# Four graph-attention layers in one launch: input layout, full-precision projections in layers 3 and 4, scaled softmax weights, a new plan of orders and banks

## What was changed

The host lays out x, adj and the weights so that each partition's data is one run; w1t is no longer loaded but made by 8 TensorE transposes and two copies, and b1 is loaded as one row and spread by a matmul. The 13 warm-up matmuls become 6. In layers D and E the norm is only max(x - mean, 0), made on VectorE from the mean alone; 1/std is applied after the projection, as the scale of the copy out of PSUM, and the projection is one fp32 matmul per chunk instead of three fp32r passes, with no high and low parts of the features and of w3 and w4. Layer C's normalisation moves from GpSimd to VectorE. The softmax weights of C, D and E are multiplied by 1/sum before they are turned (C and E on VectorE, D on GpSimd), and the ELU reads the product's bank directly. Layer 1's leaky ReLU becomes one ScalarE Prelu with one VectorE maximum over four heads. Bank table, semaphore groups and all five orders are new.

```diff
-WARM_UP = 13
+WARM_UP = 6
 ... (BANK, GROUPS: all new)
-                sp.dma_start(res[0][:, p, :, :], x_v[p]).then_inc(sem(f"x_in{p}"), 16)
+                sp.dma_start(res[0][:, p, :, :], x[:, p * G:(p + 1) * G, :]).then_inc(sem(f"x_in{p}"), 16)
             load_x(0)
-            load(w1_in.rearrange("k (c t) n -> k c (t n)", t=2), w1.rearrange("(c k) n -> k c n", k=P), "w1_in")
-            load(w1t_in[:, :, :], w1t.rearrange("(h f) k -> f h k", f=HF), "w1t_in")
+            load(w1_in[:, :, :], w1, "w1_in")
+            load(wl_in[:, :, :], wl, "wl_in")
+            load(alt_in[:, :, :], alt, "wl_in")
             load_x(1)
...
+            def turn_w1(half, after=None):
+                for hh in range(HALF_HEADS):
+                    for c in range(KC):
+                        ins = nc.tensor.transpose(cols(bank(f"w1T{half}"), hh * KC + c, P),
+                                                  w1_in[:, c * 2 + half, hh * HF:(hh + 1) * HF], ident[:, :])
+            def spread_b1(after=None):
+                mm(bank("bb1"), ones_row[:, :], b1_row[:, :], True, True).then_inc(sem("bb1"), 1)
...
             def values(X, u, after=None):
-                w = w3_s if X == "D" else w4_s
-                pe.wait_ge(*done(f"lo{LAYER[X]}", u))
-                features_times(g, p, w, bank(f"w{X}", u)[:, 0:DIM + 2]).then_inc(sem(f"w{X}"), 1)
+                w = w3_in if X == "D" else w4_in
+                pe.wait_ge(*done(f"rl{LAYER[X]}", u))
+                for c in range(KC):
+                    ins = mm(bank(f"w{X}", u)[:, 0:DIM + 2], hTf[:, p, g, c, :], w[:, c, :], c == 0, c == KC - 1)
...
             def copy_values(X, u):
-                nc.scalar.activation(val[:, p, g, :], bank(f"w{X}", u)[:, 0:DIM + 2], ACT.Copy).then_inc(sem(f"wc{X}"), 1)
+                act.wait_ge(*done(f"pow{LAYER[X]}", u))
+                n = DIM if X == "D" else DIM + 2
+                nc.scalar.activation(val[:, p, g, 0:n], bank(f"w{X}", u)[:, 0:n], ACT.Copy, bias=1.0 if X == "D" else 0.0,
+                                     scale=rstd[:, p, g:g + 1]).then_inc(sem(f"wc{X}"), 1)
-            def above_zero(X, u):
-                nc.scalar.activation(pos(p, g), bank(f"o{X}", u)[:, 0:DIM], ACT.Relu, scale=rden[:, p, g:g + 1])
             def elu_exp(X, u):
-                nc.scalar.activation(elu(p, g), bank(f"o{X}", u)[:, 0:DIM], ACT.Exp, scale=rden[:, p, g:g + 1])
+                nc.scalar.activation(elu(p, g), bank(f"o{X}", u)[:, 0:DIM], ACT.Exp, bias=0.0 if X == "E" else -1.0)
...
+            def above_mean(k, u):
+                nc.vector.tensor_scalar(norm[:, p, g, :], res[k][:, p, g, :], mv[:, p, g, 0:1], 0.0,
+                                        ALU.subtract, ALU.max).then_inc(sem(f"norm{k}"), 1)
             def maximum0(u):
-                for h in range(HEADS):
-                    ins = leaky_and_maximum(attn0(g, p)[:, h, :], cols(bank("z", u), h), SLOPE_L0, nmax0[:, p, g, h:h + 1])
+                nc.vector.tensor_reduce(nmax0[:, p, g, :], attn0(g, p), AX.X, ALU.max, negate=True).then_inc(sem("mx"), 1)
-            def low_h(k, u):       # k = 0, 2, 3
+            def low_h0(u):         # k = 0 alone
+            def score_values(u):
+                nc.vector.tensor_scalar(val[:, p, g, DIM:DIM + 2], bank("wD", u)[:, DIM:DIM + 2], rstd[:, p, g:g + 1], None, ALU.mult)
+            def over_sum(X, u):
+                nc.vector.tensor_scalar(prob(p, g), prob(p, g), rden[:, p, g:g + 1], None, ALU.mult).then_inc(sem(f"ps{X}"), 1)
-            def elu_sum(X, u):
-                nc.vector.scalar_tensor_tensor(out=new, in0=elu(p, g), scalar=1.0, in1=new, op0=ALU.min, op1=ALU.add)
+            def elu_above(X, u):   # C and D; GpSimd adds it to the residual
+                nc.vector.scalar_tensor_tensor(out=above(p, g), in0=elu(p, g), scalar=1.0, in1=bank(f"o{X}", u)[:, 0:DIM],
+                                               op0=ALU.min, op1=ALU.max).then_inc(sem(f"m{X}"), 1)
+            def positive_e(u):     # E: both on VectorE
+                nc.vector.scalar_tensor_tensor(out=res[4][:, p, g, :], in0=bank("oE", u)[:, 0:DIM], scalar=0.0,
+                                               in1=res[3][:, p, g, :], op0=ALU.max, op1=ALU.add).then_inc(sem("mE"), 1)
+            def negative_e(u):
+                nc.vector.scalar_tensor_tensor(out=new, in0=elu(p, g), scalar=1.0, in1=new, op0=ALU.min, op1=ALU.add)
 ... (the lists of steps of all engines: all new)
```

More of the change, by code:

```diff
@@ new lines, in _ @@
+            values0(1, 3, after=("az", 0))
+            turn_norm(0, 4, after=("lo0", 2))
+            scores0(2, after=("az", 1))
+            turn_weights0(0, after=("lo0", 3))
+            scores0(3, after=("t1c", 0))
+            turn_norm(0, 5, after=("xbl", 2))
+            bilinear_whole(after=("xbr", 2))
+            values0(0, 4, after=("xbl", 3))
+            values0(1, 4, after=("xbr", 3))
+            values0(1, 5, after=("az", 2))
+            values0(0, 5, after=("lo0", 4))
+            turn_norm(0, 6, after=("pc", 0))
@@ new lines, in _ @@
+            turn_norm(0, 7, after=("az", 3))
+            scores0(4, after=("lo0", 5))
+            turn_weights0(1, after=("xbl", 4))
+            attend0(0, after=("ml", 0))
+            values0(0, 6, after=("xbr", 4))
+            scores0(5, after=("xbl", 5))
+            values0(0, 7, after=("xbr", 5))
+            values0(1, 6, after=("lo0", 6))
+            values0(1, 7, after=("lo0", 7))
+            turn_weights0(2, after=("az", 4))
+            scores0(6, after=("xbl", 6))
+            scores0(7, after=("eu", 0))
@@ new lines, in _ @@
+            attend0(1, after=("xbl", 7))
+            sum_w2(after=("xbr", 6))
+            turn_weights0(3, after=("az", 5))
+            turn_weights0(4, after=("xbr", 7))
+            attend0(2, after=("pc", 1))
+            attend0(3, after=("pc", 2))
+            values_b(0, after=("eu", 1))
+            turn_weights0(5, after=("az", 6))
+            values_b(1, after=("b2s", 0))
+            attend0(4, after=("pc", 3))
+            attend0(5, after=("az", 7))
+            turn_weights0(6, after=("eu", 2))
@@ new lines, in _ @@
+            turn_weights("B", 2, after=("pcB", 1))
+            attend("B", 1, after=("eu", 6))
+            bilinear_bias(after=("pc", 7))
+            attend("B", 2, after=("mxB", 2))
+            values_b(4, after=("xn", 3))
+            turn_weights("B", 3, after=("rsB", 0))
+            values_b(5, after=("pcB", 2))
+            attend("B", 3, after=("eu", 7))
+            scores("B", 4, after=("mxB", 3))
+            turn_norm_whole(0, after=("rsB", 1))
+            scores("B", 5, after=("cc", 0))
@@ new lines, in _ @@
+            attend("B", 6, after=("gc", 1))
+            attend("C", 0, after=("rl1", 2))
+            attend("B", 7, after=("pcB", 6))
+            attend("C", 1, after=("pcB", 7))
+            scores_c(3, after=("vb", 2))
+            queries(2, after=("pcC", 0))
+            turn_weights("C", 2, after=("pcC", 1))
+            values_c(3, after=("exC", 2))
+            values_c(4, after=("rsB", 6))
+            turn_norm(2, 0, after=("mC", 0))
+            attend("C", 2, after=("rsB", 7))
+            scores_c(4, after=("mC", 1))
@@ new lines, in _ @@
+            values("D", 0, after=("exC", 3))
+            turn_weights("C", 3, after=("gc", 2))
+            turn_norm(2, 1, after=("pcC", 2))
+            turn_norm_whole(3, after=("vb", 3))
+            scores("D", 0, after=("vb", 4))
+            attend("C", 3, after=("rl2", 0))
+            values("D", 1, after=("mC", 2))
+            turn_norm(2, 2, after=("exC", 4))
+            turn_weights("C", 4, after=("pcC", 3))
+            scores_c(5, after=("wcD", 0))
+            scores("D", 1, after=("rl2", 1))
@@ new lines, in _ @@
+            values_c(5, after=("rl1", 3))
+            queries(3, after=("mxD", 0))
+            attend("C", 4, after=("mC", 3))
+            values("D", 2, after=("rl2", 2))
+            scores_c(6, after=("wcD", 1))
+            turn_weights("D", 0, after=("pcC", 4))
+            turn_weights("C", 5, after=("exC", 5))
+            turn_norm(2, 3, after=("mxD", 1))
+            scores("D", 2, after=("vb", 5))
+            turn_weights("D", 1, after=("gc", 3))
+            values_c(6, after=("mC", 4))
@@ new lines, in _ @@
+            attend("C", 5, after=("wcD", 2))
+            attend("D", 0, after=("pcD", 0))
+            values("D", 3, after=("pcC", 5))
+            turn_norm(2, 4, after=("rl2", 3))
+            turn_weights("C", 6, after=("pcD", 1))
+            scores_c(7, after=("mxD", 2))
+            scores("D", 3, after=("exC", 6))
+            attend("D", 1, after=("vb", 6))
+            values_c(7, after=("mC", 5))
+            attend("C", 6, after=("mD", 0))
+            values("D", 4, after=("rl2", 4))
@@ new lines, in _ @@
+            turn_weights("C", 7, after=("pcC", 6))
+            turn_weights("D", 2, after=("wcD", 3))
+            turn_norm(2, 5, after=("exC", 7))
```

(172 more changed lines are left out.)

1395 lines of the change are left out of this document (574 added, 821 removed), and 23 rows, old and new, of tables (BANK, GROUPS).

## The program it belongs to

```python
h = relu(layernorm(x)); x = x + L0(adj, h)   # layer 1 (4 heads of 128) and layer B (1 head)
h = relu(layernorm(x)); x = x + L1(h, adj)   # layer C, bilinear scores
h = relu(layernorm(x)); x = x + L2(h, adj)   # layer D, keeps the 16 largest weights
h = relu(layernorm(x)); x = x + L3(h, adj)   # layer E

def L2(h, adj):                                # L3: slope 0.1, no top_k
    Wh = h @ W
    e = leaky_relu((Wh @ a1)[:, :, None] + (Wh @ a2)[:, None, :], 0.2)
    attention = softmax(where(adj > 0, e, NEG_INF), axis=2)
    kth = top_k(attention, 16)[0][:, :, -1:]
    attention = where(attention < kth, 0.0, attention)
    return elu(attention @ Wh)
```

## Baseline

| | before |
|---|---|
| median of 3 runs | 141.26 us (139.71 to 141.89) |
| profiled execution: span of the slowest core (core 6) | 138.4 us |
| spans of the 8 cores | 135.3 to 138.4 us |
| PE busy | 119.6 us (86%) |
| VectorE busy | 107.7 us (78%) |
| ScalarE busy | 97.5 us (70%) |
| GpSimd busy | 85.8 us (62%) |
| chain that ended last | PE 33%, DVE 21%, POOL 13%, SPq 10%, DMA 9%, ACT 6% |
| DMA | 6815 packets, 7.00 MB; 6416 packets under 2 KB |

### Its profile

How to read it: one execution, slowest core, us unless ns; L and a number is a source line. 1 busy time by engine, 2 the same in 40 slices (tenths; PEclk the granted TensorE clock), 3 DMA queues, 4 the chain that set the end, 5 groups by cost and what they waited for, 6 DMA issues and landing times.

```text
span 138.4 us, 3018 instructions; the slowest of 8 cores (135.3 to 138.4 us)
## 1 busy us (share of the span) xinstructions
PE 119.6 (86%) x829; PEld 106.4 (77%) x829; DVE 107.7 (78%) x491; ACT 97.5 (70%) x342; POOL 85.8 (62%) x120
## 2 busy tenths in 40 slices
PE   6949999649999799999999999988988897897940
PEld 5639989529999687999999999988968673595620
DVE  1358479198899998996888759598999999987342
ACT  3032148635899849889916865777898899999990
POOL 3504207083780568898499597659876649995270
PEclk9985699986999999999999999999999999999996
DMA  3999887100000000000000000000000000011113
GB/s 85 209 319 255 245 314 214 32 2 0 2 0 5 2 0 0 0 7 0 0 0 5 0 2 7 0 0 0 0 0 5 2 0 2 0 38 43 38 62 127
DMA packets 6815, 7.00 MB, mean 51 GB/s; under 512 B 784, under 2 KB 6416, under 8 KB 6672
## 3 DMA queue, kind: packets, MB, share of 16 engines
q1 hardware_dynamic: 6384, 6.82, 17.0%
q10 hardware_dynamic: 416, 0.01, 0.2%
HBM read 5.77 MB, written 1.05 MB: 49 GB/s over the span
## 4 chain that ended last, share of the span: by engine, by line
PE 33%; DVE 21%; POOL 13%; SPq 10%; DMA 9%; ACT 6%; issue 5%; ACTq 1%; DVEq 0%; POOLq 0%
PE ps L507 26%; DMA res<-in_x 9%; SPq L283 8%; POOL res L386 6%; DVE scratch L1306 5%; POOL norm L358 4%; POOL rstd L351 3%; DVE work L1413 2%; ACT work L1055 2%; DVE res L1521 2%; DVE work L1294 2%; PE ps L693 1%; DVE split L1438 1%; PE ps L605 1%; PE ps L593 1%
## 5 line engine op out<-in xcount | busy, mean ns | idle before, releaser
L507 PE MATMUL ps<-w_s,split 128*128 128x258 f32 (+1 forms) x288 | 43.6, 301 | 1.0 <-DVE split L1438 0.5
L507 PEld LDWEIGHTS ps<-w_s,split 128*128 128x128 f32 x288 | 38.4, 198 | 2.6 <-issue 2.2
L351 POOL TENSOR_TENSOR rstd<-vare,minus_half 128x1 f32<-128x1 f32 x32 | 19.6, 620 | 18.6 <-DVE vare L1387 18.4
L386 POOL TENSOR_TENSOR res<-res,work 128x256 f32<-128x256 f32 x24 | 17.8, 744 | 9.4 <-ACT work L1055 9.3
L358 POOL TENSOR_SCALAR norm<-res,nmean,rstd 128x256 f32<-128x256 f32 x32 | 19.4, 611 | 0.8
L507 PE MATMUL ps<-val,work 128*128 128x256 f32 x64 | 19.4, 394 | 0.6 <-DVE val L1294 0.4
L1377 DVE BATCH_NORM_STATS2 stats<-res 128x6 f32<-128x256 f32 x32 | 12.9, 416 | 5.9 <-DMA res<-in_x 5.7
L365 POOL TENSOR_TENSOR work<-work,rden 128x512 f32<-128x512 f32 x8 | 8.4, 1052 | 13.3 <-DVE rden L1425 13.3
L1521 DVE SCALAR_TENSOR_TENSOR res<-work,res 128x256 f32<-128x256 f32 x24 | 11.9, 506 | 4.4 <-POOL res L386 3.2
L1413 DVE CUSTOM_DVE_ANT_0 work<-ps,work 128x128 f32<-128x128 f32 x56 | 13.7, 281 | 1.9 <-ACT work L1020 1.3
L1001 ACT ACTIVATE work<-work,nmax 128x128 f32<-128x128 f32 x32 | 12.4, 395 | 1.5 <-DVE nmax L1413 1.4
(11 more groups left out here) (98 smaller groups left out, 286.1 us busy)
## 6 DMA issues: line engine op xcount, KB each, us to landing
res<-in_x SPq DMA_DIRECT2D x4, 256.0 KB, 8.5
w_in<-in_w SPq DMA_DIRECT2D x2, 512.0 KB, 9.0
rows_s<-in_rows SPq DMA_DIRECT2D x1, 1024.0 KB, 12.7
out<-res SPq DMA_DIRECT2D x8, 128.0 KB, 1.8
w1t_in<-in_w1t SPq DMA_DIRECT2D x1, 512.0 KB, 7.2
adj_s<-in_adj SPq DMA_DIRECT2D x1, 512.0 KB, 8.6
w_in<-in_w SPq DMA_DIRECT2D x2, 256.0 KB, 12.6
b_s<-in_b SPq DMA_DIRECT2D x1, 256.0 KB, 11.4
```

The lines of the kernel that those rows point to most:

```text
L351: nc.gpsimd.tensor_tensor(rstd[:, p, g:g + 1], vare[:, p, g:g + 1], minus_half[:, :], ALU.pow)\
L386: nc.gpsimd.tensor_tensor(res[k + 1][:, p, g, :], res[k][:, p, g, :], pos(p, g), ALU.add)\
L507: return nc.tensor.matmul(out_, lhsT, rhs, start=start, stop=stop)
```

## On the chip

The kernel now needs 3.6% less time.

The kernel after took 135.42 us (median of 4 runs, 134.84 to 135.95), the kernel before on the same chips 140.49 us: a ratio of 0.964 with the interval 0.957 to 0.972, 5 us faster.

The account below looks back on a forecast made before the run. TensorE was taken to set the pace through the middle, with the gain at the end. 141.3 - 1 - 1 - 2 - 2.5 + 1 = 135.8 us, 135 with a better fill; range 128 to 141 us in 8 of 10 cases.

Parts of the forecast that it names:

- Two of its terms of 1 us each: 1 us from the start of the kernel, and 1 us from TensorE's wait for GpSimd's scaled weights.
- TensorE's added work: Layers D and E: 16 projections as four fp32 records, 1.0 us, not six fp32r, 0.89 us; zero to plus 1.5 us.
- The start: Kernel start: shorter warm-up only gives back time before w1 arrives, w1's turns replace the wait for w1t; 1 us won.
- The wait of 3.1 us for GpSimd's scaled weights: TensorE's one wait of 3.1 us for these weights may be planned away in part: 1 us won.
- The end: Last stretch: relief of GpSimd and ScalarE wins 2 us before 128 us and 2.5 us in the tail.
- GpSimd's normalisations off the chain: Within the end: GpSimd loses 24 normalisations of 0.61 us and, in D and E, its place ahead of the turn.
- ScalarE's second reading off the tail: Within the end: ScalarE loses 24 readings of 0.47 us, about 3 us of them after 120 us.
- a better fill: Better filling of the 19 us in which TensorE was idle takes the forecast from 135.8 to 135 us.
- VectorE keeps its load: VectorE gives up low parts, gains norms, scalings and a second ELU step in E, so it stops the gain early.
- The other side: Not faster: fp32 records 0.30 us, VectorE delays softmax, 141 us; chances 0.20 within 2%, 0.10 slower by over 2%.

## Afterwards

### Why the prediction was right, and where it was wrong

The main cause first. The 5 us come from the new orders and banks together with the new steps of layers D and E; as far as it was tried, neither gives them alone. They are won behind layer C: its last products start at 97.8 us before and 98.6 us after (means of 8 cores), the last projection of layer E 3.0 us sooner, and the end comes 4.6 us sooner. With the old orders, the fp32 projections changed the time by a ratio of 1.000, with the mean-only norm besides 1.015, and with E's scaled weights and the layout 1.031. With the new orders and the three passes back the kernel took 1.009 of the time before, with GpSimd's normalisation back as well 1.099; all together it is 0.964. Each of these kernels has its steps taken out of, or put into, a list planned for others, so the ratios show that lists and steps must fit, not what the best list for either would give. The likely reason, argued from busy times and not shown by itself, is in the stretch from 85 to 130 us: before, TensorE (40.1 us), VectorE (39.6) and ScalarE (39.3 of 45) were equally full, so taking work from one (VectorE to 34.9 with fp32 projections alone) left the other two where they were. After, ScalarE is relieved (35.4), and VectorE (41.1) and TensorE (40.8) are full. In this plan VectorE's low parts count: putting 16 of 0.42 us back, and the splits of w3 and w4 with them, cost 5.7 us, 2.3 us of it before the third low part. The granted clock of the start is not the cause: on two cores of the kernel after it was 1.00 and 0.76 from 12 to 25 us, their first projections began at 13.66 and 13.95 us, and they ended at 132.3 and 132.1 us.

That 135 us was predicted and 135.4 measured is in part luck. The prediction had a gain of 6.3 us from 141.3 us; measured was 5.1 us from 140.5. Two of its terms of 1 us each did not come and TensorE's added work was put 1.3 us too low, while layers D and E gave more than they were given.

**The start, 1 us won: wrong, and this is the step that failed.** The prediction said that fewer warm-up matmuls only give back time before w1 is there, and that the turns of w1 replace the wait for w1t. It took the landing of w1 for unchanged. With one run per partition, w1 was there later and unevenly: the turn of w1 began at 7.1 to 10.3 us on the eight cores, and the first projection at 14.6 us in the mean, 0.9 us later than before (13.7). With the old layout in the new kernel it began at 12.9 us, 0.8 us sooner than before, and the kernel took 133.4 us, 0.951 of the time before instead of 0.964. So the new layout costs about 2 us here, where it was given no price. In the new plan what the start gains or loses reaches the end: the 1.7 us between the two layouts at the first projection are 1.8 us at the end. In the old plan they did not: the layout alone put the first projection 1.3 us later (15.0 us), the first softmax weights were scaled no later (27.2 us, 27.5 before), and the ratio was 1.003. What held those weights in the old plan stays open. The Trainium skill, DMA: Bandwidth & Descriptors, Specifications, asks for 512 bytes or more in a transfer for full rate; nothing here goes against it, as x and the weights had rows of 1 or 2 KB already and longer runs brought no time.

**TensorE's added work, 0 to 1.5 us: size off, direction right.** A projection took 1.03 us instead of 0.89 us, 2.3 us for 16. The prediction had 1.0 us from eight records of a product of about the same width, and took the low end of its range from a granted clock near 0.83 for them. That was the mean of 12 to 25 us; these eight records ran at 22.2 to 23.8 us, and from 20 to 25 us the clock was 1.00:

```profile
20.00:25.00 5.00, 5.00 (x38) 4.71 (x37) 4.06 (x28) 4.32 (x19) 2.56 (x4) 1.00 0.66 206
```

So nothing was to be taken off. The Trainium skill, FP8 and Floating Point Precision, TensorE Precision Notes, has true fp32 as four passes through the array; the traces show it as two records of 258 ns busy each (16.5 us for 64), against one of 148 ns for fp32r (28.5 us for 192), 3.5 times as long for the same product.

**The wait of 3.1 us for GpSimd's scaled weights, 1 us won: wrong, a row of one core read as one of the kernel.** Of the eight cores before, three had this wait (3.1, 1.4 and 0.5 us) and five had none; the one with 3.1 us was the one that began its first projection earliest (12.6 us), so its wait was a lead lost again. After, all eight have it, with 0.7 or 0.8 us. TensorE was busy 14.8 of 15 us from 25 to 40 us on the slowest core after and 11.5 us before, but on five of the cores before it was busy 14.3 to 14.7 us there. No run shows a gain from this term.

**The end, 4.5 us won: right in place and size, wrong in what was credited.** The prediction summed relief engine by engine: GpSimd's normalisations off the chain, ScalarE's second reading off the tail. The time is there: on the slowest cores the last projection of E starts 3.5 us sooner, and from there to the end it takes 8.2 us instead of 9.8. In the mean of the 8 cores the time behind layer C's last products fell from 39.3 to 33.9 us, by 5.4 us, where the prediction had 4.5 and 0.8 for a better fill. But GpSimd's relief in the old orders, with fp32 projections, left the kernel at 1.015 of its time, so it was no term of its own; and the prediction gave the orders, which turned out to be needed for all of it, only a small better fill.

**VectorE keeps its load: right.** It was busy 106.5 us after 107.7, and 14.97 of 15 us from 100 to 115 us. That it limited the gain fits this row and the loss with the low parts back; it was not shown by itself.

**The other side** (fp32 records of 0.30 us, the projections adding 5 us, 141 us) did not come: a record took 0.26 us.

Open is which part of the new lists matters: the orders of D and E, or the spread of the last ELU steps. With the old orders and E's new steps, ten ELU steps ended the kernel in a heap of 4.0 us, which shows one such place, not its share of the whole. Layer 1's new leaky ReLU, layer C's norm on VectorE, and the scaled weights of C and D were not tried alone.

### What to carry to other kernels

Where three engines are equally full in a stretch, the relief of one may bring nothing, as here; price the set of reliefs, with a plan made for it, by the engine that is fullest afterwards. Keep lists and mathematics together when a change to either is judged: an old plan with new steps is no measure of the steps, nor the other way round. A layout that makes transfers fewer must still be timed at the first transfer that an engine waits for, on every core. And a wait in the row of one core is looked up on the others before it is priced.

### What the runs showed of the hardware

- Runs of one partition each made the packets fewer (5889 to 3969 in the new plan) and the first 512 KB later: TensorE's first use of w1 was at 7.3 us in the mean with rows of 2 KB, at 8.9 us with one run per partition, and the spread over the cores grew from 0.8 to 3.1 us. The three kernels with the new layout and three fp32r passes had means of 8.6 to 8.9 us too. Why was not measured.
- TensorE's granted clock between 12 and 25 us differed between cores that ran the same steps: the three cores of the kernel after that had waited 0 to 1.5 us for w1 had 1.00, the full 2.4 GHz, and the five that had waited 2.1 to 4.4 us had 0.74 to 0.77, a mixture of the two levels. The wait alone does not decide it: in the kernel with three fp32r passes put back and w3 and w4 split earlier, two cores that had waited 2.9 us for w1 had 1.00, and one that had waited 1.2 us had 0.75. Nor did it decide the end: a core with 1.00 and one with 0.74 both ended at 132.6 us (cores 5 and 0).
- An fp32 tensor_scalar of 128x256 from and to SBUF took 0.41 us on VectorE and 0.66 us on GpSimd, and GpSimd's power of 128 numbers 0.58 us.
